# Norms of batch 0 before the moments of batch 1, and another order and bank plan for the first score tiles, in a four-layer attention and feed-forward kernel

## What was changed

VectorE normalises batch 0 of the two 16-head layers after the residual of batch 1 and before the moments of batch 1. TensorE runs the scores of tile 0 after the transposes of batch 1 and before the queries of batch 1. Tile 1's scores go in banks 0 to 3, as tile 0's do, tile 2's in banks 4 to 7, and tile 3's in banks 0 to 3, as tile 4's do; the waits go with them. ScalarE copies the queries of batch 0 before it copies the transposed batch 1.

```diff
         def scores_at(t):
-            return NS if t < TPB and t % 2 else 0
+            return NS if t == 2 else 0
...
             def attention16(n, k):
 
+                def turned_in(b):
+                    norm_transposes(k, tiles=range(TPB * b, TPB * (b + 1)))
+
                 def queries_of(b):
-                    norm_transposes(k, tiles=range(TPB * b, TPB * (b + 1)))
-                    keep_warm(5 - b, 1, 2)
                     pe.wait_ge(xnT_b_ok[b], k)
                     nc.tensor.matmul(bank[:, 6 + b, :], w16[:, n, WQ, :], xnT[:, b, :], start=True, stop=True)\
                         .then_inc(q16_in_psum, 1)
@@ -1139,10 +1140,11 @@
                     if t == 0:
                         pe.wait_ge(q16_hi_ok, B * n + 1)
                     elif t == 1:
-                        keep_warm(at, 1)
+                        pe.wait_ge(max16_ok, 2 * (NT * n + 1))
+                    elif t == 2:
                         pe.wait_ge(q16_hi_ok, B * (n + 1))
                         pe.wait_ge(q16_copied, n + 1)
-                    elif t <= TPB:
+                    elif t == TPB - 1:
                         pe.wait_ge(max16_ok, 2 * (NT * n + t - 1))
                     else:
                         pe.wait_ge(max16_ok, 2 * (NT * n + t))
@@ -1260,11 +1262,17 @@
                     if part == len(pieces[b]) - 1:
                         last.then_inc(res_in_psum, 1)
 
+                turned_in(0)
+                keep_warm(5, 1, 2)
                 queries_of(0)
-                queries_of(1)
+                turned_in(1)
+                keep_warm(4, 1, 2)
                 pe.wait_ge(kv16_spread, (2 + B * NR) * (n + 1))
                 pe.wait_ge(strips_made, 4)
-                for t in range(TPB + 1):
+                scores(0)
+                queries_of(1)
+                keep_warm(4, 1)
+                for t in range(1, TPB + 1):
                     scores(t)
                 shift_transposes(0)
                 if n == 0:
@@ -1621,7 +1629,6 @@
                 for b in range(B):
                     act.wait_ge(xT_in_psum, NT * k + TPB * (b + 1))
                     nc.scalar.activation(xnT[:, b, :], bank[:, 4 + b, :], ACT.Copy).then_inc(xnT_b_ok[b], 1)
-                for b in range(B):
                     act.wait_ge(q16_in_psum, B * n + b + 1)
                     nc.scalar.activation(q16[HI][:, b, :], bank[:, 6 + b, :], ACT.Identity,
                                          bias=vec_cols[:, row:row + 1]).then_inc(q16_hi_ok, 1)
@@ -1932,6 +1939,15 @@
+            def layer_norm16(k, result):
+
+                result(0)
+                layer_stats(0)
+                result(1)
+                normalise(k, 0)
+                layer_stats(1)
+                normalise(k, 1)
...
-            layer_norm(4, result3)
+            layer_norm16(4, result3)
             attention16(0, 4)
...
-            layer_norm(6, result5)
+            layer_norm16(6, result5)
             attention16(1, 6)
```

## The program it belongs to

```python
x = x + _L0_xattn_ref(ctx_1024, _layernorm(x), ...)
x = x + _L0_ffn_ref(_layernorm(x), ...)
x = x + _L1_xattn_ref(_layernorm(x), ctx_1024, ...)
x = x + _L1_ffn_ref(_layernorm(x), ...)
x = x + _L2_xattn_ref(_layernorm(x), ctx_1024, ctx_1024, mask, ...)
x = x + _L2_ffn_ref(_layernorm(x), ...)
x = x + _L3_xattn_ref(_layernorm(x), ctx_1024, ctx_1024, ...)
x = x + _L3_ffn_ref(_layernorm(x), ...)

# the 16-head attention (L3 has no mask)
qh, kh, vh = (proj(q, Wq, bq), proj(k, Wk, bk), proj(v, Wv, bv))   # 16 heads of 8 columns
scores = jnp.einsum('bhqd,bhkd->bhqk', qh, kh) / math.sqrt(DH)
scores = jnp.where(mask, -jnp.inf, scores)
attn = jax.nn.softmax(scores, axis=-1)
out = jnp.einsum('bhqk,bhkd->bhqd', attn, vh)
return out.transpose(0, 2, 1, 3).reshape(b, -1, D) @ Wo + bo
```

## Where the time went without the edit

| | |
|---|---|
| time, median of 3 runs | 482.29 us (479.91 to 489.06) |
| the profiled execution's own time | 485.79 us |
| its span in the profile | 483.8 us |
| busy share of the span: PE, DVE, ACT, POOL | 91%, 66%, 49%, 23% |
| mean granted clock of TensorE | 0.972 of full |

### One profiled run, no edit

How to read it: one execution, slowest core, us unless ns; L and a number is a source line. 1 busy time by engine, 2 the same in 40 slices (tenths; PEclk the granted TensorE clock), 3 DMA queues, 4 the chain that set the end, 5 groups by cost and what they waited for, 6 DMA issues and landing times.

```text
span 483.8 us, 8176 instructions
## 1 busy us (share of the span) xinstructions
PE 438.0 (91%) x2857; PEld 323.3 (67%) x2857; DVE 317.2 (66%) x760; ACT 238.6 (49%) x443; POOL 109.3 (23%) x166
## 2 busy tenths in 40 slices
PE   8879999999999999998999888899997797999566
PEld 4758889999999999777999665464543343444225
DVE  3737787777777777657433876631569764176995
ACT  3656767777677776445344222254337124413722
POOL 4660007124040000125150451600002220010400
PEclk9989999999999999979999997999999998999979
DMA  6959700000000000000000000000000000000001
GB/s 162 267 148 105 45 1 2 0 0 0 0 0 0 0 1 1 0 1 1 1 1 0 0 1 0 2 1 1 1 0 1 1 1 0 1 2 0 0 1 45
DMA packets 29086, 9.66 MB, mean 20 GB/s; under 512 B 18015, under 2 KB 28545, under 8 KB 29057
## 3 DMA queue, kind: packets, MB, share of 16 engines
q1 hardware_dynamic: 27804, 8.66, 10.7%
q10 hardware_dynamic: 1253, 0.61, 0.4%
HBM read 8.74 MB, written 0.52 MB: 19 GB/s over the span
## 4 chain that ended last, share of the span: by engine, by line
PE 67%; DVE 20%; ACT 5%; issue 3%; DMA 2%; SPq 1%; POOL 1%; DVEq 0%; ACTq 0%; POOLq 0%
PE bank L896 6%; PE bank L501 6%; PE bank L503 6%; PE bank L502 6%; PE bank L1037 6%; PE bank L886 5%; PE bank L885 5%; PE bank L496 4%; PE bank L917 3%; PE bank L1229 3%; PE bank L1234 2%; PE bank L1208 2%; DVE unit_max L1868 2%; DVE max L2089 2%; DVE hT L2265 2%
## 5 line engine op out<-in xcount | busy, mean ns | idle before, releaser
L496 PE MATMUL bank<-ones 128*128 128x512 f32 (+1 forms) x142 | 69.7, 622 | 3.1 <-POOL ident L572 1.8
L1838 DVE TENSOR_TENSOR probT_lo<-bank,probT_hi 128x512 fp32r<-128x512 f32 (+1 forms) x80 | 55.1, 689 | 23.7 <-ACT probT_hi L1513 23.6
L1513 ACT ACTIVATE probT_hi<-bank 128x512 fp32r<-128x512 f32 (+1 forms) x80 | 47.6, 595 | 42.6 <-PE bank L896 42.6
L1831 DVE TENSOR_REDUCE neg_max<-bank 128x1 f32<-128x589 f32 x64 | 49.2, 768 | 20.2 <-PE bank L886 18.9
L1504 ACT ACTIVATE shared<-bank,neg_max 128x589 f32<-128x589 f32 x64 | 48.0, 749 | 6.7 <-DVE neg_max L1831 6.7
L660 POOL TENSOR_TENSOR rstd<-var_eps,minus_half 128x4 f32<-128x4 f32 x14 | 14.7, 1049 | 159.1 <-DVE var_eps L1785 159.1
L896 PE MATMUL bank<-ident,shared 128*128 128x128 f32 (+1 forms) x320 | 48.0, 272 | 0.4 <-ACT shared L1504 0.4
L496 PEld LDWEIGHTS bank<-ones 128*128 128x128 f32 x142 | 26.8, 206 | 27.3 <-issue 23.9
L896 PEld LDWEIGHTS bank<-ident,shared 128*128 128x128 f32 (+1 forms) x320 | 39.8, 142 | 2.7 <-ACT shared L1504 0.6
L2089 DVE TENSOR_REDUCE max<-bank 128x8 f32<-128x616 f32 x32 | 24.0, 794 | 17.1 <-PE bank L1163 17.0
L2011 DVE SCALAR_TENSOR_TENSOR x_residual<-bank,gate,x_residual 128x128 f32<-128x128 f32 x64 | 17.9, 345 | 22.3 <-PE bank L1037 22.3
(11 more groups left out here) (381 smaller groups left out, 1005.3 us busy)
## 6 DMA issues: line engine op xcount, KB each, us to landing
shared<-in_mask_Bx16xSxS_bk SPq DMA_DIRECT2D x8, 154.0 KB, 7.9
shared<-in_L_xattn_Wkv SPq DMA_DIRECT2D x8, 128.0 KB, 4.6
w<-in_L_ffn_W SPq DMA_DIRECT2D x1, 1024.0 KB
shared<-in_L_xattn_Wq SPq DMA_DIRECT2D x4, 128.0 KB, 5.4
x_residual<-in_x ACTq DMA_DIRECT2D x2, 256.0 KB, 5.4
shared<-in_L_xattn_Wo SPq DMA_DIRECT2D x4, 128.0 KB, 5.3
out_x<-x_residual SPq DMA_DIRECT2D x1, 256.0 KB, 2.3
out_x<-x_residual SPq DMA_DIRECT2D x2, 128.0 KB, 1.8
```

Source lines behind the costliest of these rows:

```text
L496: nc.tensor.matmul(bank[:, at, 0:blocks * P].rearrange("p (n m) -> p n m", n=blocks), ones[:], ones[:].unsqueeze(1).to_broadcast([P, block ...
L1513: nc.scalar.activation(probT[HI][0:n, SLOT[c], :], bank[0:n, PT_BANK[b][c], :], ACT.Copy)\
L1831: nc.vector.tensor_reduce(neg_max[:, b, i:i + 1], scores0(i), AX.X, ALU.max, negate=True)\
L1838: nc.vector.tensor_tensor(probT[LO][0:n, SLOT[c], :], bank[0:n, PT_BANK[b][c], :], probT[HI][0:n, SLOT[c], :].bitcast(F32), ALU.subtract). ...
```

## Measured

New time over old: 1.0064, so slower.

Over 21 executions each, the changed kernel took 485.99 us (median, 483.04 to 490.42) and the kernel before 482.30 us. The ratio is 1.0064, 95% interval 1.0038 to 1.0091: slower by about 3.1 us (1.8 to 4.4 by the interval). The forecast was 482.9 us, slower by 0.6 us.

The account below looks back on a forecast made before the run. It took a chain through VectorE, GpSimd, TensorE and ScalarE, ahead of the two 16-head attentions, to set the time. Terms: -0.1-0.5+1.2 = +0.6 us, so 482.9 us, range 480.0 to 486.0.

Parts of the forecast that it names:

- the fifth tile: Second 16-head layer: scores wait for the fourth tile's maxima, shift transposes start 1.8 us after them, not 0.5; loss about 1.2 us.
- Second layer, ahead of the maxima: Second 16-head layer: first scores 1.2 us sooner, second tile as before near 388.9 us, fourth tile's maxima near 394.4; gain 0.1 us.
- First layer: First 16-head layer: the same sum gives a gain of 0.5 us ahead of the maxima, with nearly nothing lost behind.
- the fifth tile's masks and scores fit beside VectorE's shift: First 16-head layer: no filler before the fifth tile, so its work fits beside the shift and nearly nothing is lost.
- The rival of the prediction: TensorE's gap before batch 1's transposes lowers the clock, query matmuls 1.2 us not 0.6; about 493 us; slower by over 2%: 0.03.

## Review

### Why the prediction was right in direction and too small in size

The prediction was +0.6 us: a gain of 0.5 us in the first 16-head layer with nearly nothing lost behind it, and in the second layer a gain of 0.1 us ahead of the fourth tile's maxima and a loss of 1.2 us behind them. The measured ratio is 1.0064 (1.0038 to 1.0091), about 3.1 us, and the time 485.99 us, just inside the upper end of the predicted 480.0 to 486.0. At equal mean clock the changed kernel is 1.4 us slower (plus or minus 0.4). The direction was right for the reason given, the fifth tile; of the other two terms one had the wrong sign and one was too small, and they are told below.

**The main cause is the fifth tile of scores, in the second 16-head layer.** The new bank plan puts the fourth and the fifth tile in the same banks, so the fifth tile's scores wait for the fourth's maxima (TensorE idle for 1.60 us), then a filler of 1.12 us runs, then the scores, and only behind these the shift transposes: 1.7 us after the maxima, where it was 0.5. This is shown from both sides. With that one wait put into the kernel before, and nothing else changed, the ratio was 1.0100 (1.0052 to 1.0149; 1.9 us slower at equal clock, plus or minus 0.7). With the filler moved from behind the wait to in front of it in the second layer, the changed kernel's ratio fell to 0.9979 (0.9938 to 1.0020; -0.1 us at equal clock, plus or minus 0.5); with such fillers in both layers it was +0.1 us at equal clock. Putting the old bank plan back under the new order did not help (+1.4 us, plus or minus 0.5): the fifth tile's wait was gone, but the second tile now waited for ScalarE's last copy of the queries, which had become later, and the maxima of the second tile began 3.12 us after those of the first instead of 2.46. In its profile the second layer, from the second residual addition to the first exponential, took 18.72 us, and with the new bank plan at full clock 18.78. The prediction named this step and its 1.2 us, and the second layer's trace has it to the tenth: from the maxima to the turned scores 1.92 us before, 3.12 after.

**Second layer, ahead of the maxima: right mechanism, term too small.** The prediction let the first scores start sooner and the second tile start as before, for a gain of 0.1. In a profile with the full clock there (of the kernel with one filler more in the first layer) the first scores came 0.2 us sooner than it said, and scores, queries and filler between the first and the second tile took 2.55 us, as the matmuls overlap, where it summed some 2.9 from the rows. The fourth tile's maxima ended 14.38 us after the start of the second residual addition instead of 14.99: a gain of 0.6. So the layer as a whole lost 0.6 us (18.78 against 18.19), not 1.1.

**First layer: this step failed, by sign.** A gain of 0.5 was predicted; at full clock the stage from the second residual addition to the first exponential took 21.46 us in the new order (with a filler in TensorE's idle stretch; 21.45 in a second such kernel) and 20.07 in the old (with the fifth tile's wait, which costs nothing in this layer: 4.55 us from the fourth maxima to the exponential, 4.56 without it), a loss of 1.4. Two things were missed. First, the profile of before held a stretch at half clock just there (query matmuls of 2.07 us, granted clock 0.69), and the prediction's durations come from that profile; without it the old order has the fourth maxima at 15.53 us of the stage, not 16.88, and the new one at 15.92. The new order isn't ahead there at all: GpSimd's rstd for batch 0 takes 1.38 us in this layer, VectorE waits for it 0.97 us, and batch 1's moments now stand behind that wait. The changed kernel:

```profile
296.92 1.11 DVE L1932 TENSOR_SCALAR xn<-x_residual,meanvar,rstd 128x128 f32<-128x128 f32 x4 [0.97 <-POOL rstd L660]
```

The new order of the norms alone, with nothing else changed, had the fourth maxima at 16.43 us, 0.9 later than the old.

Second, batch 1's queries come later, so GpSimd's low part of them starts 10.81 us into the stage (306.08) and not 9.06 (302.48 in the profile of the old order, whose second residual addition starts at 293.42, the new one's at 295.27), and the rest of GpSimd's program with it. Its two key products of 1.22 us then lie on top of VectorE's two shift operations, which took 1.01 and 1.17 us instead of 0.82 and 0.36. In the rows each of them ends within 0.1 us of the end of the GpSimd operation that it met: 312.23 beside 312.18, and 313.44 beside 313.36. Where GpSimd ran none of these products, in the second layer, the same two took 0.20 and 0.23 us. And with the old bank plan put back under the new order, the first product had only 0.22 us to run when the first shift operation began; this took 0.27 us, while the second, which met the second product, took 1.17:

```profile
307.33 1.22 POOL L719 TENSOR_TENSOR probT_hi<-k_hi,head_in_strip 128x616 fp32r<-128x616 f32 x1
308.33 0.27 DVE L2108 TENSOR_SCALAR shift<-max 128x64 fp32r<-128x64 f32 x1
```

The Trainium skill, page "SBUF — State Buffer", section "SBUF: two separate sides", says that VectorE and GpSimd share a pair of ports under an exclusive lock, held for a whole instruction, which a VectorE operation needs in a two-port mode, or with two inputs in SBUF while the GpSimd operation reads SBUF. The trace agrees for the second shift operation, which has two inputs in SBUF; the first has one, and whether it ran in a two-port mode no trace here shows. The prediction also said that the fifth tile's masks and scores fit beside VectorE's shift in this layer; that held, but it did not look at what GpSimd does beside the shift. No run here took GpSimd's products away, so this second part is read from traces alone.

**The rival of the prediction didn't happen.** It was that the gap on TensorE between batch 0's queries and batch 1's transposes would pull the clock down. The granted clock was 1.00 there in the first layer (296 to 308 us), and the new order of norms alone, which has that gap, gave 0.9989 (0.9944 to 1.0034). What did happen is a fall from 0.99 to 0.50 behind the idle stretch ahead of the fifth tile, in the first layer of the profiled execution; that layer took 23.21 us from the second residual addition to the first exponential, and 21.46 in a kernel that differs only by a filler in the stretch, whose clock stayed at 1.00. But the idle stretch isn't shown to be the cause: with the fifth tile's wait alone in the kernel before, TensorE was idle for the same 1.60 us and the clock stayed at 1.00, and with the norms alone there was no such wait (TensorE was idle for 1.46 us a little later, ahead of the shift transposes) and the clock fell to 0.57 at the same place.

**What stays open.** Some 1.7 of the 3.1 us are the difference between the ratio and the distance at equal clock. They would be a lower clock in the changed kernel's executions (0.9679 on average) than in the kernel before, whose clock wasn't recorded beside them; in two other sets this had 0.9704 and 0.9746, with medians 2.6 us apart, so how much of it the change makes is open. The wait alone had 0.9667, and a filler in the first layer's stretch gave 0.9745, but with fillers in both layers it was 0.9705, so this isn't settled. Nor does the sum close: at full clock the two stages lose 1.4 and 0.6 us, 2.0 together, where whole executions at equal clock show 1.4. With the second layer's filler moved some 0.9 should have stayed, and -0.1 was measured. So the first layer's 1.4 us, as large as the fifth tile's cost by the profiles, doesn't show in whole executions, and why is open.

### What to carry to other kernels

A bank plan that frees one tile early binds another later: look for the pair of tiles that now share banks, and for what stands behind the second of them in the engine's order; a filler belongs in front of a wait, where the time is lost anyway, and not behind it (here that move was worth 1.5 us at equal clock). An operation made earlier on one engine shifts what a third engine does meanwhile, and its new neighbour can cost more than the move gained. And before a profile's durations go into a sum, read the granted clock of that very stretch: two profiles of one program can differ there by more than the change is worth.

### What was not expected of the hardware

The same program ran in distinct times tied to its mean granted clock: the kernel before took 480.5 us at 0.986, 482.5 at 0.975, 485.5 at 0.965 and 487.1 at 0.958 (means of its executions on one chip). That is 6.6 us, and 7 by a fitted slope of 0.25 us for 0.001 of clock, more than twice the effect of the change. The half clock fell in different places in different profiles (from 298 to 302 us before, from 312 to 318 and 376 to 384 us after). The Trainium skill, page "TensorE: Matmul & The Clock Gate", section "Part 1: The HAM clock gate (the "warmup" mystery)", says that the number of matmuls at the low clock at a kernel's start varies from run to run of one kernel. These executions agree in that one kernel's low clock varies, and here the low stretches also lay hundreds of us behind the start.

The clock also reaches the path through fillers, matmuls whose result nobody reads. Ten of them stand ahead of the second layer's transposes; at full clock they took 4.51 us and ended before the norms were ready, at 0.55 they took 6.97 us (row below, the changed kernel's timeline), and the transposes of batch 0 started 3.0 us later than where they weren't in the way (4.65 us after the start of the second residual addition, not 1.62). From that addition to the first exponential the second layer took 20.90 us there, and 18.78 at full clock.

```profile
378.67 6.97 PE L496 MATMUL bank<-ones 128*128 128x512 f32 x10
```
